# The waits and drains at the head of the search's VectorE steps, in a two-layer graph network

### What does this kernel compute?

```python
def reference(x, adj, ...):                       # x [4096, 128], adj [4096, 4096], f32
    h = relu(layernorm(x))
    A1 = alpha * adj; A1.diagonal += 1 - alpha
    x = x + relu((A1 @ h) / A1.sum(1)[:, None] @ W.T + b)            # first layer
    h = relu(layernorm(x))
    z = leaky_relu(lap_mul(adj, h) @ W1 + b1, 0.1)                    # second layer
    d2 = max(sq[:, None] + sq[None, :] - 2 * (z @ z.T), 0)            # 4096 x 4096
    S = exp(-sqrt(d2 + 1e-10) / 2)
    S = where(rank of S in its row < 4, S, 0)                         # 4 nearest of each node
    x = x + lap_mul(S + adj, h) @ W2 + b2
# lap_mul(A, x) = d[:, None] * (A @ (d[:, None] * x)), d = A.sum(1) ** -0.5
```

### Which lines change?

The drain at the head of `whole_row`, `segments` and `candidates` goes, and in the first two the wait for the row's four evictions is a plain `wait_ge`. The drains inside the functions stay.

```diff
             def whole_row(t):
-                dve.drain()
                 k = t % K
-                wait_apart(dve, pair_free, (t + 1) * PAIRS)
+                dve.wait_ge(pair_free, (t + 1) * PAIRS)
                 nc.vector.max(top8[:, k, :], rows[t % ROW_SLOTS][:, :])
                 dve.drain()
                 nc.vector.max_index(idx8[:, k, :], top8[:, k, :], rows[t % ROW_SLOTS][:, :]).then_inc(row_free, 1)
...
             def segments(t):
 
                 i, k = divmod(t, K)
-                dve.drain()
-                wait_apart(dve, pair_free, (t + 1) * PAIRS)
+                dve.wait_ge(pair_free, (t + 1) * PAIRS)
                 nc.vector.tensor_reduce(seg_max, rows[t % ROW_SLOTS][:, :].rearrange("p (s f) -> p s f", s=SEGMENTS),
                                         AX.X, ALU.max).then_inc(seg_ready, 1)
...
             def candidates(t):
 
                 i, k = divmod(t, K)
-                dve.drain()
                 dve.wait_ge(cand_in[k // 2], (i + 1) * NEAR * DMA)
                 if i > 0:
                     dve.wait_ge(near_found, i)
                 nc.vector.max(top8[:, k, :], cand[k // 2])
```

### What does the profiler show before the change?

One profiled execution on the slowest core, in us unless ns is written; L12 is line 12 of the kernel. 1 busy time (PEld: TensorE's weight loads), 2 busy tenths in 40 slices (PEclk: granted clock), 3 DMA queues, 4 the chain that ended last, 5 costly groups with the idle time before them and its releaser, 6 DMA issues. The chain is left out here.

```text
span 916.7 us, 9331 instructions
## 1 busy us (share of the span) xinstructions
PE 857.9 (94%) x3077; PEld 558.5 (61%) x3077; DVE 669.3 (73%) x746; ACT 477.8 (52%) x663; POOL 307.9 (34%) x403
## 2 busy tenths in 40 slices
PE   5999999999999888999888898999899999999993
PEld 2445656777777667777666676777676444444442
DVE  6799999999999967999389998999899501111212
ACT  4322242252434366777799997999787022222222
POOL 2100000020101010000425464455456367777773
PEclk9999999999999989999999998999899999999996
DMA  9876756656464777887724376676676979999982
GB/s 329 305 291 239 277 219 230 235 188 230 144 223 149 266 280 276 298 332 295 247 112 185 119 238 176 186 253 180 210 214 185 308 263 348 320 366 339 348 284 60
DMA packets 55662, 223.36 MB, mean 244 GB/s; under 512 B 7616, under 2 KB 16704, under 8 KB 36672
## 3 DMA queue, kind: packets, MB, share of 16 engines
q1 hardware_dynamic: 43456, 207.63, 64.1%
q0 software_dynamic: 6784, 12.60, 4.9%
q10 hardware_dynamic: 5376, 2.56, 1.0%
HBM read 185.01 MB, written 37.75 MB: 243 GB/s over the span
## 5 line engine op out<-in xcount | busy, mean ns | idle before, releaser
L673 ACT ACTIVATE a_hi<-ring 128x2048 fp32r<-128x2048 f32 x64 | 122.1, 1913 | 131.3 <-PE psum L436 73.2
L415 PE MATMUL psum<-ring,h 128*128 128x512 f32 x384 | 167.1, 592 | 0.0
L892 DVE TENSOR_TENSOR a_lo<-ring,a_hi 128x2048 fp32r<-128x2048 f32 x64 | 146.0, 2286 | 14.3 <-ACT a_hi L673 13.9
L748 ACT ACTIVATE rows<-psum,neg_sq 128x1024 f32<-128x1024 f32 x128 | 139.1, 1102 | 5.2 <-PE psum L536 4.8
L1322 POOL DMA_INDIRECT gathered<-scaled_features,idx_now x128 | 122.9, 960 | 43.8 <-issue 37.5
L886 DVE TENSOR_TENSOR acc<-acc,ring 128x2048 f32<-128x2048 f32 x56 | 131.2, 2343 | 5.2
L415 PE MATMUL psum<-ring,feat_a 128*128 128x512 f32 x288 | 129.1, 601 | 0.0
L415 PEld LDWEIGHTS psum<-ring,h 128*128 128x128 f32 x384 | 72.0, 190 | 86.1 <-issue 86.1
L427 PE MATMUL psum<-a_hi,feat_b_hi 128*128 128x512 f32 x256 | 105.0, 410 | 4.5 <-ACT a_hi L673 2.3
L1224 POOL TENSOR_TENSOR pow_out<-pow_in,neg_half 128x8 f32<-128x8 f32 x8 | 19.0, 2376 | 264.4 <-DVE pow_in L944 264.4
L756 ACT ACTIVATE psum<-z_half 128x1024 f32<-128x1024 f32 x96 | 98.7, 1029 | 13.9 <-PE psum L548 2.5
(11 more groups left out here) (147 smaller groups left out, 1118.1 us busy)
## 6 DMA issues: line engine op xcount, KB each, us to landing
ring<-in_at SPq DMA_DIRECT2D x148, 1024.0 KB, 5.0
early_tiles<-in_at SPq DMA_DIRECT2D x32, 512.0 KB, 5.6
rows_a<-rows SPq DMA_DIRECT2D x32, 512.0 KB, 3.9
rows_b<-rows SPq DMA_DIRECT2D x32, 512.0 KB, 2.9
x_sb<-in_x SPq DMA_DIRECT2D x8, 256.0 KB, 7.9
scaled_features<-h POOLq DMA_DIRECT2D x8, 256.0 KB, 4.4
gathered<-scaled_features,idx_now POOLq DMA_INDIRECT x128, 5.1
out<-out_sb ACTq DMA_DIRECT2D x8, 256.0 KB, 7.6
```

The source lines that it names most:

```text
L415: last = nc.tensor.matmul(psum[:, bank, :], feat[:, s * K + k, :], slot(n)[:, k, :], start=(first and k == 0), stop=(final and k == K - 1))
L673: nc.scalar.activation(a_parts2[0][:, m % 2], slot(n), ACT.Copy).then_inc(hi_ready, 1)
L748: nc.scalar.activation(rows[t % ROW_SLOTS][:, q * 2 * CHUNK:(q + 1) * 2 * CHUNK], pair_banks(at), ACT.Identity, scale=2.0, bias=neg_sq[:, ...
L892: return nc.vector.tensor_tensor(a_parts2[1][:, m % 2], slot(n), a_parts2[0][:, m % 2].bitcast(F32), ALU.subtract)
```

### What were the times without the change?

| | before |
|---|---|
| time, median of 3 | 917.01 us |
| time of the profiled execution | 918.47 us |
| its span | 916.7 us |
| busy: PE, DVE, ACT, POOL | 857.9, 669.3, 477.8, 307.9 us |
| L1096 segment maxima, DVE | x16, mean 4420 ns |
| L1087 whole-row maximum, DVE | x16, mean 4428 ns |
| L1089 whole-row indices, DVE | x16, mean 4419 ns |
| L748 eviction of a pair, ACT | x128, mean 1102 ns |
| L756 seed of a pair, ACT | x96, mean 1029 ns |
| L1322 gather, POOL | x128, 122.9 us busy |

### What was expected?

VectorE, slowest in the search at 32.25 us a group, would fall to about 30.8, level with TensorE. Heads give 9.0 + 2.4 = 11.4 us, of which 8 to 9 arrive: 908.5 us, range 903 to 914.

### What happened to the run time?

The edit saved 1.6% of the run time.

The changed kernel takes 903.08 us (median of 4 runs, 900.77 to 904.8), against 916.28 us for the kernel before in the same comparison (4 runs, 915.25 to 919.75): 13.2 us less. The measured ratio is 0.9839, 95% interval 0.9803 to 0.9874; like the ratios further down it is not the quotient of the two medians, which is 0.9856 here.

What follows compares the result with a forecast made beforehand.

Steps and rivals of the forecast that it cites:

- the sum of the heads: VectorE's gaps at 32 row and 16 candidate heads of the search: 9.0 + 2.4 = 11.4 us saved, 1.4 a group.
- what was taken off for other engines: Search: TensorE's limit, late fetches and late square roots leave 8 to 9 us of the 11.4 us.
- VectorE is the slowest engine of the search: Search: four engines close, VectorE slowest at 32.25 us a group of four tiles, with hardly a wait.
- A row's head saves 0.28 us: Row heads on VectorE: 0.20 us gap becomes a start 0.08 us early, some 0.28 us each, 9.0 us over 32.
- A candidate's head saves about 0.15 us, since one of its two waits stays apart: Candidate heads on VectorE, gap 0.17 us before most: perhaps 0.15 us saved each, 2.4 us over 16.
- Only 8 to 9 us arrive, because TensorE at 7.71 us a tile becomes the limit: Search from tile 10: TensorE, 30.8 us a group, limits two thirds of the tiles; 8 to 9 us come off.
- TensorE's stalls may shrink: TensorE in the search: some stalls, put down to full row buffers, may shrink; no size given.
- Late fetches cost more when the buffers run less full: Candidate fetches: rows stored later as ScalarE runs less far ahead; in the strongest counter-case, new 2 us fetches give 919 us.

Runs made afterwards that it cites:

- the kernel before with the lighter matmuls: Kernel before the change, with one of the two blocks of the early product left out: 918.41 us, ratio 1.0004.

### Why was the prediction right in direction and too small?

The main cause: past the first four tiles, and but for a few late fetches of candidates, VectorE alone sets the pace of the search, before and after, and a drain at the head of a step makes that step wait until the one before it has ended. Without drains a head begins 0.08 to 0.09 us before that end, instead of 0.17 to 0.20 us behind it. With only the three drains taken out, and the row waits left as separate instructions, the kernel took 902.53 us, against 903.08 us for the full change and 917.97 us for the kernel before in the same comparison (916.28 us beside the full change).

The prediction expected 8.5 us less, and 13.2 came, 12.9 of them in the search. Of the 4.4 us between 8.5 and 12.9, 2.6 are in the sum of the heads, counted at 11.4 us and worth 14.0, and 1.8 in what was taken off for other engines, 2.9 us where 1.1 were lost.

- **VectorE is the slowest engine of the search.** Right. Its group of four tiles went from 32.25 to 30.50 us, and its stretch of the search from 262.95 to 250.09 us; what follows the search took 196.6 us before and 195.7 after, so it moved along, as said. Three of its eight groups before took some 2 us more, for the first evictions or for a late fetch of candidates, so that "hardly a wait" holds for the other five.
- **A row's head saves 0.28 us.** Right: 0.20 us of gap became 0.08 of overlap. The trace of before had such a head already, a small reduction with a wait and no drain. The drain is 0.17 us of the 0.28, and the separate wait and increment behind it 0.11. The Trainium skill, in "VectorE: DVE Perf Modes", section "The DRAIN you can't avoid", says that the next operation on VectorE starts before the flush of the one ahead is over, unless it is held. The trace agrees, as far as its records show it: without drains the heads begin 0.08 to 0.09 us before the record ahead ends.
- **A candidate's head saves about 0.15 us, since one of its two waits stays apart.** This step failed in its size: the head saved 0.25 us, 4.0 us over 16 heads instead of 2.4. The separate wait had been counted as a cost that stays. It costs behind a drain: in the kernel before, the two candidate heads of the first group have one wait and a gap of 0.09 us, the others two waits and 0.17. Without the drain all those that no late fetch holds up overlap by 0.08 to 0.09 us. For the rows, with the drains kept and the waits joined, the gap fell by 0.11 us, from 0.20 to 0.09, and the kernel took 914.68 us against 917.97; with the drains gone and the waits apart, the whole-row heads lost nothing and the segment heads 0.06 us. The other 1.0 us that the sum lacked is in records that are 0.01 to 0.02 us shorter each, a term that it did not have.
- **Only 8 to 9 us arrive, because TensorE at 7.71 us a tile becomes the limit.** This step failed outright, in its mechanism: TensorE never became the limit, and 12.9 us arrived. TensorE and ScalarE fill three row buffers. VectorE after the change goes at 30.50 / 4 = 7.63 us a tile, so that from tile 10 on TensorE loses 0.08 us a tile of its lead (the time by which a row is complete before VectorE takes it up), some 1.8 us over 22 tiles. The trace shows this: at the whole-row steps of tiles 15, 19, 23 and 27 the row had been complete for 3.0, 2.7, 2.3 and 2.0 us when VectorE took it up. That 2.0 us was the smallest lead from tile 10 on. VectorE waited for an eviction three times in the whole search, all in the first four tiles. With one of two parts of the early product left out, which gave TensorE 9.4 us of idle time between 530 and 690 us, the changed kernel took 901.56 us and its search stretch was 249.57 us, against 903.08 and 250.09. There was some luck in the lead: at tiles 5 to 9 it had been as low as 0.3 to 0.6 us on the whole-row steps, and a late fetch at the candidates of tile 8, 1.9 us, brought it to 2.45 at tile 11. What the search had taken without that fetch isn't shown.
- **TensorE's stalls may shrink.** They did, and nothing shows that it was worth anything by itself. Before, TensorE idled 5.9 us of 170 and its granted clock was 0.96; after, it was busy for all of 160 us at 1.00. But the stalls were VectorE's own lateness handed on: in the kernel before ScalarE, in its fixed order, stood for 8.3 us in three places at the similarities of a group whose distances VectorE had not yet delivered, and TensorE's banks stayed full meanwhile. The three row buffers took that up: past the start, VectorE had no gap ahead of a row longer than its usual 0.20 to 0.21 us. That TensorE's load didn't matter either is shown by the kernel before with the lighter matmuls, 918.41 against 917.97 us; in it ScalarE even stood five times for the square roots, 12.3 us in all.
- **Late fetches cost more when the buffers run less full.** In sum they didn't: VectorE waited 4.1 us for fetched candidates before and 3.0 us after. But the waits moved. The one at tile 8, 1.9 us, is there in all three kernels without drains (1.2 to 1.9 us) and in none with them, so it may well come from the shorter lead, as the prediction said; that isn't shown. The waits of 2.1 and 1.8 us of the kernel before are gone instead, and two of 0.7 and 0.4 us stand near the end.

Of the 14.0 us the last 1.1 are accounted for roughly: the heads of tiles 0, 1 and 3 wait for ScalarE in any case and can't save their 0.28 us each, about 0.8 us, and the rest lies in late fetches and single delays of 0.3 to 0.4 us, which fall differently in each execution. The chain of waits of the kernel before ran through TensorE from 660 to 702 us, and the prediction's 7.71 us a tile were read from it. That chain shows TensorE's pace but no limit. It enters VectorE at 703.44 us by an eviction that ended at 703.36 us and belongs to tile 31, while the step there takes up tile 30, whose row had been complete since 698.65 us, 4.8 us earlier; VectorE's gap was its usual 0.20 us.

### What carries over to other kernels?

A drain at the head of a step whose inputs come from other engines is pure cost, some 0.25 to 0.28 us here together with what it makes the separate waits cost, as it forbids the overlap with the step before as well as adding its own time; the drains between an operation and the one that reads its result are another matter and stayed. Look for one head in the trace that has no drain, and price the others by it. And before a gain is cut down because a second engine is level with the first, compare the lead that it has in the trace with the difference per tile times the tiles: 0.08 us x 22 is 1.8 us, and from there on the lead never fell below 2.0 us. Count which eviction a step really waits for before a wait or a chain is put down to an engine: the one named at 703.44 us was the next tile's, and the right one had ended 4.8 us before.

### What did the runs show of the hardware?

- A wait and an increment of a semaphore as instructions of their own cost 0.11 us behind a drain (gap 0.20 against 0.09 us). Without a drain they cost nothing behind an index search of 0.22 or 0.42 us (overlap 0.08 to 0.09 us with them and without them), and 0.06 to 0.07 us behind an operation of 0.16 or 0.17 us.
- Without a drain the whole-row maximum that follows an index search is also recorded as shorter, 4.41 against 4.43 us.
- TensorE's clock followed its idle time. In the kernel before it idled from about 559 to 562 us, then ran at half its clock (granted 0.50 from 562 to 566 us, that is 1.2 instead of 2.4 GHz), with two 512-column matmuls recorded at 1.05 us instead of some 0.62, and was back at 1.00 by 569 us (matmul rows, then two stretches with the granted clock third from the end):

```profile
558.16 0.61 PE L536 MATMUL psum<-z_hi,z_lo 128*128 128x512 f32 x2
561.74 1.22 PE L536 MATMUL psum<-z_norm,pick 128*128 128x512 f32 x2 [2.97 <-ACT rows L748]
562.76 1.05 PE L536 MATMUL psum<-z_hi 128*128 128x512 f32 x2
...
568.68 0.63 PE L536 MATMUL psum<-z_lo,z_hi 128*128 128x512 f32 x2
```

```profile
562.00:566.00 4.00, 4.00 (x9) 2.88 (x10) 3.63 (x5) 3.77 (x5) 2.49 (x13) 0.50 0.72 293
569.00:575.00 6.00, 6.00 (x26) 4.61 (x25) 5.72 (x4) 4.70 (x5) 4.95 (x5) 1.00 0.61 124
```

Such rows look costly. Here VectorE went on through these 7 us without a wait for a row beyond its usual gap of 0.20 us.
